# Transposing transfers for the context and second-norm rows of token tiles 0 to 2, output projections inside feed-forward products, and alternating PSUM banks

## Chip, cores, metric

One core of one Trainium2 chip. The metric is the device time of one launch in microseconds, the median of several runs. The profile is one execution of the same program, taken by the hardware profiler; its durations belong to that execution.

## What is computed

16 items x[512, 512] go through a transformer layer with 16 heads of 32 and a hidden width of 2048:

```python
h = layernorm(x, gamma1, beta1)
Q, K, V = h @ Wq + bq, h @ Wk + bk, h @ Wv + bv      # split into 16 heads
attn = softmax(where(causal, Q @ K.T / sqrt(32), -inf))
x1 = x + (attn @ V) @ Wo + bo
h2 = layernorm(x1, gamma2, beta2)
x2 = x1 + gelu(h2 @ W1 + b1) @ W2 + b2
return x + gate * (x2 - x)                            # one gate per item
```

## The kernel before

Each item has four token tiles of 128 rows. A matrix product in full precision is made of three fp16 products: every operand is split into a high and a low half (ScalarE, ACT here, casts the high half; VectorE, DVE here, subtracts it to give the low half), and TensorE (PE) multiplies high by high, high by low and low by high. Items are pipelined. For item i PE goes through three stages: `project(i)` makes the query, key and value products (units of 12 matmuls; the first six units, `EARLY`, are made already during the attention of item i-1); `feed_1(i-1)` makes the hidden layer of the item before, 16 blocks, with the score products of item i for the row maxima between them; `attention(i)` goes through 47 steps. NG = 44 of these steps each take one group of heads of one token tile: step s makes the transposed scores of group s (`scores_t`, line 754 of the profile), a slice of filler matmuls (`dense`), and the values of group s-3 (lines 926 and 928). ACT makes exponentials and high halves in step s, POOL (GpSimd) masks, DVE makes the low halves of group s-2 in step s, and reads a row maximum per step up to 18.

The fillers are an order written out by `_jobs`, `QUOTA` and `FILLERS` (lines 103 to 107): "F" is `feed_2` of item i-1 (line 853, 48 matmuls for each token tile t), "W" the output projection `output` of item i (line 866, 12 matmuls for each of tiles 0 to 2), "Q" the units of item i+1 (line 804). `QUOTA` says how many F and W matmuls each step takes. Before the change the order is F0, W0, F1, W1, F2, W2, F3. Tile 3's projection and its norm fall in `tail_step`, inside `project(i+1)`: context turn after unit 6, projection after unit 7, turn of the second norm's rows after unit 10.

A projection needs the context with channels on partitions, and `feed_1` needs the rows of the second norm (`x1`, normalized in place) so. Both come from row tiles of 128 tokens. `side_turn` (PE) transposes such a tile by four matmuls against an fp32 identity (`turn`, line 735) into the bank `side_ps`, `high` (ACT, line 577) and `low` (DVE, line 1044) split it from PSUM into `h2_hi` and `h2_lo`. `CTX_AT` and `NORMS` say at which steps: context at 9, 18 and 32, second norm at 20, 30 and 44. The rows of the first norm go another way already: ACT casts the high half of the rows (line 563), DVE subtracts (line 1161), and SP (SyncE's queue) issues a transposing transfer of 128 rows by 1024 fp16 (`z_turn`, line 362) into `z_all`.

The PSUM banks `dense0` (`side_ps`) and `dense1` (`ff_ps`) hold turns and projections, and feed-forward tiles. `attention_rows` (DVE, line 1196) makes `att` from a projection, POOL adds the residual (`residual`, line 477, into `x1`) and a bias (`residual_bias`, line 471, onto `att`), DVE forms statistics (lines 1076, 1080), POOL the inverse deviation (lines 463, 466), DVE the norm (line 1084) and the new base rows (`base_rows`, line 1202). `output_rows` (DVE, line 1209) makes `out_sb`, which SP stores (line 367), and then SP loads the base tile again (line 379).

SP works in order. In `steps(i)` it takes `z_turn`, loads, guard rows (line 373) and `rows_out` of output tiles 0 to 2; at the border to the next item, `iteration(i)`, it issues 12 stack transfers of queries (`stack_parts(i, 0)`, line 352, which waits for all transposed scores of the item before), `rows_out` of output tile 3, and 12 stack transfers of keys:

```python
def iteration(i):
    stack_parts(i, 0)
    if i > 1:
        rows_out(i - 1, TT - 1)
    stack_parts(i, 1)
    steps(i)
```

Of the kernel before, what the change touches and what calls it, by code (L numbers as in the profile page):

```python
# [18 lines left out]
ALU = mybir.AluOpType  # L19
# [55 lines left out]
def feed_uses(j):  # L75
# [24 lines left out]
CTX_AT = {0: 9, 1: 18, 2: 32}  # L100


_jobs = [(kind, t, n) for t in range(TT) for kind, count in (("F", F_MMS), ("W", W_MMS if t < TT - 1 else 0))
         for n in range(count)]
# [14 lines left out]
W_DONE = [sum(e < s for e in W_EVAC) for s in range(STEPS)]  # L119
_W_STEPS = [s for s in range(STEPS) if any(x[0] == "W" for x in FILLERS[s])]  # L120


NORMS = {("h2", 0): (16, 18, 20), ("h2", 1): (27, 28, 30), ("h2", 2): (40, 42, 44)}
# [30 lines left out]
_ORDER = [("ctx", TT - 1), ("h2", TT - 1)] + [job for jobs in SIDE for job in jobs]  # L154
LAST_SIDE = _ORDER[-1]


def on_trans(job):
    return job[1] == TT - 1
# [18 lines left out]
def build(nc, x, gate, wq, bq, wk, bk, wv, bv, wo, bo, w1, b1, w2, b2, gamma1, beta1, gamma2, beta2, out):  # L178
# [10 lines left out]
    with ExitStack() as ctx:  # L189
# [32 lines left out]
        h2_hi, h2_lo = sb("h2_hi", [P, DK, T], F16), sb("h2_lo", [P, DK, T], F16)  # L222
# [9 lines left out]
        out_sb = sb("out_sb", [P, C])  # L232
# [6 lines left out]
        ones = out_sb[:, 0:P]  # L239
# [13 lines left out]
        setup = out_sb[:, P:]  # L253
# [15 lines left out]
        side_ps, ff_ps = dense_ps  # L269
# [24 lines left out]
        side_filled, side_high, side_low = sem("side_filled"), sem("side_high"), sem("side_low")  # L294
        p_filled, p_high, p_low = sem("p_filled"), sem("p_high"), sem("p_low")
# [45 lines left out]
        def _(sp):  # L341
# [39 lines left out]
            def steps(i, first=False):  # L381
# [169 lines left out]
        def _(act):  # L551
            def high(i, job):

                act.wait_ge(side_filled, side(i, job) + 1)
                high_of(*job, trans_ps[0] if on_trans(job) else side_ps)

            def z_rows_high(i, t):
# [5 lines left out]
                act.activation(z_parts(t)[:, 0], xn[:, t % 2], ACT.Copy).then_inc(zrow_high, 1)  # L563

# [87 lines left out]
            def context_copy(i, qt, part):  # L652
# [3 lines left out]
                if part == 0 and n:  # L656
                    act.wait_ge(side_filled, side(i, ("ctx", (qt - 1) % TT)) + 1)
# [3 lines left out]
            def attention(i, first):  # L661
                for s in range(STEPS):
# [6 lines left out]
                    for job in SIDE[s]:  # L669
                        high(i, job)  # L670
# [61 lines left out]
        def _(pe):  # L732
# [110 lines left out]
            def feed_2(f, t, n):  # L843
# [104 lines left out]
            def attention(i, first):  # L948
# [5 lines left out]
                for s in range(STEPS):  # L954
# [8 lines left out]
                    for job in SIDE[s]:  # L963
# [68 lines left out]
        def _(dve):  # L1032
# [359 lines left out]
```

## Time and profile before

| | |
|---|---|
| time of the runs | median 2765.69 us of 3 (2763.86 to 2767.27) |
| the profiled execution | 2762.72 us, of which span 2761.0 us |
| PE busy | 2631.6 us, 95% of the span |
| DVE, ACT, POOL busy | 1928.6 us (70%), 1410.9 us (51%), 654.8 us (24%) |

The span is the time from the first to the last instruction on the core; the execution's own time has a little around it. "Busy" is the union of the times of an engine's instructions. A matmul's duration reaches from its start to its modelled end and overlaps the next one, so PE's durations don't add up; what a group of matmuls takes of PE is read from the starts.

### The profile page before, as it was taken

To read this page: it belongs to the slowest core of one execution; us is meant where nothing else is said; L and a number is where in the kernel's file an instruction comes from. 1 tells how busy PE (TensorE), PEld (TensorE's weight loads), DVE (VectorE), ACT (ScalarE), POOL (GpSimd) and SP (SyncE) were. 2 spreads that over 40 slices of the span, in tenths; PEclk is the share of its full clock that TensorE was granted. 3 is DMA by queue.
4 is the path that set the end of the run, shared out by engine and by line. 5 is a ranking of instruction groups with operands and counts; after the bars stand their busy time and mean duration, and the time that the engine had idled before them with its cause. 6 is when DMAs were issued, how large, how long until landed. Compare 5 with 4: busy or idle time off the path is not lost.

```text
span 2761.0 us, 50562 instructions
## 1 busy us (share of the span) xinstructions
PE 2631.6 (95%) x19262; PEld 1427.7 (52%) x19262; DVE 1928.6 (70%) x4272; ACT 1410.9 (51%) x2339; POOL 654.8 (24%) x1310
## 2 busy tenths in 40 slices
PE   7858999999999999999999999999999999999989
PEld 5534554555555455555545555554555555455544
DVE  3575867778686776868677685867768686776852
ACT  3384463736546373654637355463735546273641
POOL 1232131312213132221313222131322213132220
PEclk9658999999999999999999999999999999999999
DMA  4412112031211202121120212112031211303000
GB/s 128 102 62 54 32 47 54 24 71 31 70 32 43 58 24 70 32 66 36 40 62 24 70 32 63 38 34 67 19 75 32 62 39 31 71 17 77 25 16 16
DMA packets 209537, 134.38 MB, mean 49 GB/s; under 512 B 86928, under 2 KB 179088, under 8 KB 208784
## 3 DMA queue, kind: packets, MB, share of 16 engines
q1 hardware_dynamic: 203616, 129.56, 18.7%
q8 instruction: 152, 2.49, 0.4%
q10 hardware_dynamic: 5680, 1.60, 0.3%
q14 instruction: 89, 0.73, 0.1%
HBM read 46.69 MB, written 16.78 MB: 23 GB/s over the span
## 4 chain that ended last, share of the span: by engine, by line
PE 84%; DVE 8%; ACT 3%; issue 2%; POOL 1%; ACTq 1%; SPq 0%; DMA 0%; POOLq 0%; DVEq 0%
PE dense L839 23%; PE dense L853 19%; PE score L804 17%; PE trans L754 4%; PE dense L866 4%; PE value L926 3%; PE score L898 3%; DVE score L1177 2%; DVE pt_lo L1057 2%; PE score L904 2%; PE trans L839 2%; PE trans L866 2%; PE value L928 1%; PE dense L735 1%; PE score L909 1%
## 5 line engine op out<-in xcount | busy, mean ns | idle before, releaser
L620 ACT ACTIVATE probs<-trans,small 128x512 f32<-128x512 f32 (+1 forms) x704 | 518.8, 739 | 354.6 <-PE trans L754 302.0
L1057 DVE TENSOR_TENSOR pt_lo<-probs,pt_hi 128x512 f16<-128x512 f32 (+1 forms) x704 | 486.9, 695 | 238.8 <-PE value L928 186.2
L853 PE MATMUL dense<-w_hi,g_all 128*128 128x512 f16 x2048 | 648.7, 379 | 2.5 <-DVE out_sb L1209 2.5
L497 POOL TENSOR_SCALAR_AFFINE_SELECT probs<-probs 128x128 f32<-128x128 f32 (+2 forms) x704 | 293.2, 418 | 1042.1 <-ACT probs L620 1041.4
L610 ACT ACTIVATE probs<-dense,b,small 128x512 f32<-128x512 f32 x240 | 186.7, 778 | 488.6 <-PE dense L839 488.6
L573 ACT ACTIVATE pt_hi<-probs 128x512 f16<-128x512 f32 (+1 forms) x704 | 408.7, 581 | 22.1 <-POOL probs L497 16.8
L853 PE MATMUL dense<-w_lo,g_all 128*128 128x512 f16 x1024 | 387.8, 379 | 0.0
L839 PE MATMUL dense<-h_hi,w_hi 128*128 128x512 f16 x960 | 364.7, 380 | 1.4 <-DVE h_lo L1044 1.4
L839 PE MATMUL dense<-h_hi,w_lo 128*128 128x512 f16 x960 | 364.6, 380 | 0.0
L839 PE MATMUL dense<-h_lo,w_hi 128*128 128x512 f16 x960 | 364.5, 380 | 0.0
L1177 DVE CUSTOM_DVE_ANT_0 score<-score,mask_wide 128x512 f32<-128x512 f32 (+1 forms) x512 | 317.1, 632 | 41.2 <-PE score L898 39.0
L853 PEld LDWEIGHTS dense<-w_hi,g_all 128*128 128x128 f16 x2048 | 195.2, 97 | 180.8 <-DVE out_sb L1209 4.0
L804 PE MATMUL score<-z_all,w_hi 128*128 128x512 f16 x960 | 287.1, 380 | 0.0
L926 PE MATMUL value<-v_all,pt_hi 128*128 128x66 f16 x2560 | 243.0, 193 | 31.1 <-DVE pt_lo L1057 28.4
L754 PE MATMUL trans<-stacks 98*128 98x128 f16 x2560 | 263.6, 222 | 2.6 <-ACT probs L620 2.6
L926 PEld LDWEIGHTS value<-v_all,pt_hi 128*128 128x128 f16 x2560 | 204.8, 99 | 114.9 <-DVE pt_lo L1057 32.7
L928 PE MATMUL value<-v_all,pt_lo 128*128 128x34 f16 x2560 | 233.6, 181 | 0.0
L928 PEld LDWEIGHTS value<-v_all,pt_lo 128*128 128x128 f16 x2560 | 175.8, 97 | 79.1 <-issue 0.3
L1091 DVE SCALAR_TENSOR_TENSOR g_all<-score,bs_qk,g_all 128x512 f16<-128x512 f32 x120 | 90.1, 751 | 163.6 <-ACT g_all L583 163.4
L898 PE MATMUL score<-stacks 96*128 96x512 f16 (+1 forms) x512 | 176.4, 363 | 27.6 <-DVE rmax L1177 26.4
L1129 DVE SCALAR_TENSOR_TENSOR g_all<-probs,scale,g_all 128x512 f16<-128x512 f32 x256 | 192.2, 751 | 9.1
L754 PEld LDWEIGHTS trans<-stacks 98*128 98x128 f16 x2560 | 174.5, 98 | 42.9 <-issue 3.4
(188 smaller groups left out, 3968.6 us busy)
## 6 DMA issues: line engine op xcount, KB each, us to landing
stacks<-g_all SPq DMA_DIRECT2D x384, 128.0 KB, 2.4
xn<-in_x SPq DMA_DIRECT2D x64, 256.0 KB, 2.9
out<-out_sb SPq DMA_DIRECT2D x64, 256.0 KB, 2.0
base<-in_x SPq DMA_DIRECT2D x60, 256.0 KB, 2.9
g_all<-in_L_cond_W SPq DMA_DIRECT2D x4, 2048.0 KB, 8.9
stacks<-max_rows SPq DMA_DIRECT2D x128, 4.0 KB, 1.8
base<-in_x ACTq DMA_DIRECT2D x2, 512.0 KB, 5.4
stacks<-in_L_cond_Wq SPq DMA_DIRECT2D x1, 1024.0 KB, 8.3
```

The source lines that it names most:

```text
L497: pool.affine_select(out=own, in_=own, compare_op=ALU.is_ge, fill=0.0, base=0, pattern=[[0, heads], [1, P]], channel_multiplier=-1).then_i ...
L573: act.activation(pt_hi[:, g % 3, 0:width], probs[:, g % 3, 0:width], ACT.Copy).then_inc(p_high, 1)
L620: act.activation(probs[:, g % 3, 0:width], trans_ps[g % 2][:, 0:width], ACT.Exp, bias=log_p, scale=exp_scale).then_inc(exp_done, 1)
L754: last = pe.matmul(trans_ps[g % 2][:, b * P:(b + 1) * P], stacks[0:GUARD_ROW + 2, 1, j, dt, kt * P:(kt + 1) * P], stacks[0:GUARD_ROW + 2, ...
L804: mm = pe.matmul(ps[:], a, b, start=(step == 0), stop=(step == UNIT_MMS - 1))
L839: last = pe.matmul(ps[:], ws[:, k, j * P:(j + 1) * P], hs[:, k], start=(k == 0 and n == 0), stop=(k == DK - 1 and n == 2))
L853: mm = pe.matmul(ff_ps[:], gsrc[:, j, t * P:(t + 1) * P], wsrc[:, j], start=(n == 0), stop=(n == F_MMS - 1))
L898: pe.matmul(ps[:, 0:width], stacks[0:GUARD_ROW, 0, j, dt, qt * P:(qt + 1) * P], stacks[0:GUARD_ROW, 1, j, dt, 0:width], start=True, stop=True,
L926: pe.matmul(ps[:, h], pt_hi[:, g % 3, b], v_all[:, kt, h0 + a], start=(h == 0 and kt == 0), stop=False, skip_group_check=True)
L928: last = pe.matmul(ps[:, h, 0:DH + 2], pt_lo[:, g % 2, b], v_all[:, kt, h0 + a, 0:DH + 2], start=False, stop=(h0 + a == whole.stop - 1 and ...
L1057: dve.tensor_tensor(pt_lo[:, g % 2, 0:width], probs[:, g % 3, 0:width], pt_hi[:, g % 3, 0:width], ALU.subtract).then_inc(p_low, 1)
L1177: dve.tensor_tensor_reduce(row, row, mask_wide[:, T - width:T], 1.0, LOWEST, ALU.add, ALU.max, rmax[:, qt % 2, j, dt:dt + 1]).then_inc(max ...
```

## The change

- Context rows and second-norm rows of tiles 0 to 2 no longer pass PE. ACT casts them (`row_high`) and DVE subtracts (`row_low`) into a new tile `row_parts`, and SP issues a transposing transfer (`row_turn`) into `h2_all`, which holds `h2_hi` and `h2_lo` together. `ROW_AT` sets the steps: ACT at 8, 17, 32 for the context, 22, 36, 45 for the second norm; DVE and SP one step later. `row_parts` is one buffer: each cast waits until the transfer before it has landed.
- The projection of tile t starts after the first 10 matmuls (`W_AFTER`) of feed-forward tile t+1. First steps of W0 to W2: 12, 24 and 37 (11, 22 and 35 before); their evacuations 15, 27 and 40 (14, 25 and 38 before). The statistics, norm and base steps of the second norm move with them.
- Feed-forward tiles alternate between the two dense banks, and a projection uses the bank of its own feed-forward tile. PE's waits are set anew for that.
- The tile `out_sb` is gone: output rows are written to `att`. `attention_rows` waits for the store of the output row of the same tile of the item before.
- Setup values that lay in `out_sb` lie in parts of `w2_lo` and `h2_all`.

The diff, cut to its core (no assertions, no blank lines):

```diff
@@ -97,11 +97,13 @@
-CTX_AT = {0: 9, 1: 18, 2: 32}
-_jobs = [(kind, t, n) for t in range(TT) for kind, count in (("F", F_MMS), ("W", W_MMS if t < TT - 1 else 0))
-         for n in range(count)]
+W_AFTER = 10
+_w_jobs = [[]] + [[("W", t, n) for n in range(W_MMS)] for t in range(TT - 1)]
+_f_jobs = [[("F", t, n) for n in range(F_MMS)] for t in range(TT)]
+_jobs = [job for fs, ws in zip(_f_jobs, _w_jobs) for job in fs[:W_AFTER] + ws + fs[W_AFTER:]]
@@ -116,29 +118,27 @@
-W_DONE = [sum(e < s for e in W_EVAC) for s in range(STEPS)]
-_W_STEPS = [s for s in range(STEPS) if any(x[0] == "W" for x in FILLERS[s])]
-NORMS = {("h2", 0): (16, 18, 20), ("h2", 1): (27, 28, 30), ("h2", 2): (40, 42, 44)}
+NORMS = {("h2", t): (e + 2, e + 4, e + 5) for e, t in W_EVAC.items()}
-SIDE = [[] for _ in range(STEPS)]
-for _t in range(TT - 1):
-    SIDE[CTX_AT[_t]].append(("ctx", _t))
-for _tile, _at in NORMS.items():
-    SIDE[_at[2]].append(_tile)
-CTX_TURN = {t: s for s in range(STEPS) for kind, t in SIDE[s] if kind == "ctx"}
-W_START = {t: min(s for s in _W_STEPS if any(x[:2] == ("W", t) for x in FILLERS[s])) for t in range(TT - 1)}
+ROW_AT = {8: ("ctx", 0), 17: ("ctx", 1), 22: ("h2", 0), 32: ("ctx", 2), 36: ("h2", 1), 45: ("h2", 2)}
+ROW_JOBS = [ROW_AT[s] for s in sorted(ROW_AT)]
+W_START = {t: min(s for s in range(STEPS) if any(x[:2] == ("W", t) for x in FILLERS[s])) for t in range(TT - 1)}
@@ -229,14 +230,14 @@
-out_sb = sb("out_sb", [P, C])
+row_parts = sb("row_parts", [P, 2, C], F16)
-ones = out_sb[:, 0:P]
+ones = w2_lo[:, FJ - 1, C // 2:].bitcast(F32)
@@ -309,12 +312,25 @@
+def turned(i, job):
+    kind, t = job
+    return (ctx_turned if kind == "ctx" else h2_turned), 16 * ((TT - 1) * i + t + 1)
+def ff_bank(t):
+    return dense_ps[(t + 1) % 2]
+def w_bank(i, t):
+    return ff_bank(t) if i else dense_ps[0]
@@ -362,9 +378,16 @@
+def row_turn(i, job):
+    kind, t = job
+    sp.wait_ge(rows_low, row_count(i, job))
+    sp.dma_start_transpose(h2_all[:].rearrange("p s k t -> p (s k) t")[:, :, t * P:(t + 1) * P],
+                           row_parts[:].rearrange("p s c -> p (s c)")).then_inc(turned(i, job)[0], 16)
-    sp.dma_start(out_rows[f, t], out_sb[:]).then_inc(stored, 16)
+    sp.dma_start(out_rows[f, t], att[:]).then_inc(stored, 16)
@@ -397,6 +420,8 @@
+if s - 1 in ROW_AT:
+    row_turn(i, ROW_AT[s - 1])
@@ -561,6 +586,18 @@
+def row_high(i, job):
+    kind, t = job
+    if kind == "ctx":
+        act.wait_ge(ctx_ready, VP * (TT * i + t + 1))
+    else:
+        act.wait_ge(h2_ready, TT * i + t + 1)
+    n = ROW_JOBS.index(job)
+    if n or i:
+        act.wait_ge(*turned(i if n else i - 1, ROW_JOBS[n - 1]))
+    rows = ctx_rows if kind == "ctx" else x1
+    act.activation(row_parts[:, 0], rows[:], ACT.Copy).then_inc(rows_high, 1)
@@ -654,7 +691,10 @@
 if part == 0 and n:
-    act.wait_ge(side_filled, side(i, ("ctx", (qt - 1) % TT)) + 1)
+    if qt:
+        act.wait_ge(rows_low, row_count(i, ("ctx", qt - 1)))
+    else:
+        act.wait_ge(side_filled, side(i, ("ctx", TT - 1)) + 1)
@@ -824,14 +864,16 @@
+pe.wait_ge(*turned(f, ("h2", TT - 2)))
-    elif j == 1:
+    elif j == 0:
+        pe.wait_ge(att_ready, TT * f + TT - 1)
@@ -846,11 +888,15 @@
+elif n == 0 and t == 1:
+    pe.wait_ge(gelu_done, FJ * (f + 1))
 elif n == 0:
-    pe.wait_ge(out_ready, TT * f + t + 1)
+    pe.wait_ge(out_ready, TT * f + t)
+    if f + 1 < B:
+        pe.wait_ge(att_ready, TT * (f + 1) + t - 1)
-mm = pe.matmul(ff_ps[:], gsrc[:, j, t * P:(t + 1) * P], wsrc[:, j],
+mm = pe.matmul(ff_bank(t)[:], gsrc[:, j, t * P:(t + 1) * P], wsrc[:, j],
@@ -858,9 +904,16 @@
 if n == 0:
-    pe.wait_ge(side_low, side(i + (t == TT - 1), ("ctx", t)) + 1 + (
-        sum(map(len, SIDE[CTX_TURN[t] + 1:W_START[t]])) if t < TT - 1 else 0))
+    if t == TT - 1:
+        pe.wait_ge(side_low, side(i + 1, ("ctx", t)) + 1)
+    else:
+        pe.wait_ge(*turned(i, ("ctx", t)))
+        if i:
+            pe.wait_ge(out_ready, TT * (i - 1) + t + 2)
+        elif t:
+            pe.wait_ge(att_ready, t)
+        else:
+            pe.wait_ge(qkv_low, QKV)
@@ -960,14 +1013,6 @@
-for job in SIDE[s]:
-    if job == ("ctx", 0):
-        pe.wait_ge(qkv_low if first else gelu_done, QKV if first else FJ * i)
-    else:
-        pe.wait_ge(side_low, side(i, job))
-    if W_DONE[s]:
-        pe.wait_ge(att_ready, TT * i + W_DONE[s])
-    side_turn(i, job, side_ps)
@@ -1047,7 +1092,12 @@
-    low_of(*job, trans_ps[0] if on_trans(job) else side_ps)
+    low_of(*job, trans_ps[0])
+def row_low(i, job):
+    dve.wait_ge(rows_high, row_count(i, job))
+    rows = ctx_rows if job[0] == "ctx" else x1
+    dve.tensor_tensor(row_parts[:, 1], rows[:], row_parts[:, 0], ALU.subtract).then_inc(rows_low, 1)
@@ -1193,6 +1243,8 @@
+if i:
+    dve.wait_ge(stored, 16 * (TT * (i - 1) + t + 2))
@@ -1204,9 +1256,9 @@
-dve.wait_ge(base_ready, TT * (f + 1))
+dve.wait_ge(base_ready, TT * (f + 1) + (t if f + 1 < B else 0))
-dve.scalar_tensor_tensor(out_sb[:], ff_ps[:], gate_before, base[:, t], ALU.mult,
+dve.scalar_tensor_tensor(att[:], ff_bank(t)[:], gate_before, base[:, t], ALU.mult,
```

## Rows read from the trace of the kernel before

**Rows 1.** The page, part 1: busy us (share of the span) and instructions of each engine.

```profile
PE 2631.6 (95%) x19262; PEld 1427.7 (52%) x19262; DVE 1928.6 (70%) x4272; ACT 1410.9 (51%) x2339; POOL 654.8 (24%) x1310
```

**Rows 2.** Stretches: length; busy PE, PEld, DVE, ACT, POOL; PE clock; DMA share; GB/s.

```profile
1547.84:1709.28 161.44, 158.67 (x1189) 85.14 (x1188) 117.35 (x262) 84.93 (x142) 39.46 (x80) 1.00 0.19 47
1611.00:1646.00 35.00, 33.35 (x317) 19.48 (x318) 32.11 (x88) 26.17 (x49) 14.76 (x30) 1.00 0.05 16
140.00:240.00 100.00, 57.57 (x525) 38.31 (x524) 70.11 (x134) 71.98 (x108) 37.09 (x52) 0.63 0.13 43
```

**Rows 3.** Timeline of PE: start us, us, engine, line, operation, count; two turns.

```profile
1625.25 0.60 PE L735 MATMUL dense<-ident,ctx_rows 128*128 128x128 f32 x4
1625.69 0.59 PE L853 MATMUL dense<-w_hi,g_all 128*128 128x512 f16 x2
...
1669.97 0.38 PE L853 MATMUL dense<-w_hi,g_all 128*128 128x512 f16 x1
1670.48 0.63 PE L735 MATMUL dense<-ident,ctx_rows 128*128 128x128 f32 x4
1670.94 0.38 PE L853 MATMUL dense<-w_lo,g_all 128*128 128x512 f16 x1
```

**Rows 4.** Line 735, one of its groups: duration ns least/median/largest, first and last start.

```profile
L735 PE MATMUL dense<-ident,ctx_rows x192: 272/273/448, 139.6 to 2633.3; 128*128 128x128 f32 x192
```

**Rows 5.** Who waited for whom, PE, whole span: us in total, times, longest us.

```profile
PE dense L853 <- DVE out_sb L1209: 2.5, 3, 0.8
```

**Rows 6.** Groups of instructions by form, DVE: busy us, mean ns, idle before.

```profile
L1044 DVE TENSOR_TENSOR h_lo<-dense,h_hi 128x512 f16<-128x512 f32 x96 | 65.5, 682 | 0.0
...
L1161 DVE TENSOR_TENSOR pt_lo<-xn,pt_lo 128x512 f16<-128x512 f32 x32 | 21.9, 684 | 0.0
```

**Rows 7.** DMA issues by tile: count, KB each, median us from issue to landing.

```profile
out<-out_sb SPq DMA_DIRECT2D x64, 256.0 KB, 2.0
base<-in_x SPq DMA_DIRECT2D x60, 256.0 KB, 2.9
g_all<-in_L_cond_W SPq DMA_DIRECT2D x4, 2048.0 KB, 8.9
...
z_all<-pt_hi SPq DMA_TRANSPOSE x32, 3.1
```

**Rows 8.** Timeline of SP's queue at the border between two items.

```profile
1693.53 7.94 SPq L352 DMA_DIRECT2D stacks<-g_all  x12
...
1703.18 0.43 SPq L379 DMA_DIRECT2D base<-in_x  x1
1708.23 7.87 SPq L352 DMA_DIRECT2D stacks<-g_all  x12
1724.00 1.27 SPq L362 DMA_TRANSPOSE z_all<-pt_hi  x1
```

**Rows 9.** Timelines of DVE, POOL and PE at the same border.

```profile
1699.24 0.75 DVE L1091 SCALAR_TENSOR_TENSOR g_all<-score,bs_qk,g_all 128x512 f16<-128x512 f32 x1
...
1709.32 0.75 DVE L1196 SCALAR_TENSOR_TENSOR att<-trans,small,bo_row 128x512 f32<-128x512 f32 x1 [1.12 <-PE trans L866]
...
1710.16 1.26 POOL L477 TENSOR_TENSOR x<-base,att 128x512 f32<-128x512 f32 x1 [15.33 <-DVE att L1196]
...
1714.40 0.56 POOL L466 TENSOR_TENSOR small<-small,c_half 128x1 f32<-128x1 f32 x1
...
1716.40 0.54 DVE L1084 TENSOR_SCALAR x<-x,mv,small 128x512 f32<-128x512 f32 x1
...
1717.00 0.66 PE L735 MATMUL trans<-ident,x 128*128 128x128 f32 x4
...
1721.66 0.23 PE L904 MATMUL score<-stacks 96*128 96x128 f16 x1 [0.95 <-DVE v_all L1094]
```

**Rows 10.** Timelines of DVE and PE, steps 10 and 12 of one item.

```profile
1626.60 0.69 DVE L1057 TENSOR_TENSOR pt_lo<-probs,pt_hi 128x512 f16<-128x512 f32 x1 [0.45 <-PE value L928]
...
1630.31 0.33 PE L754 MATMUL trans<-stacks 98*128 98x128 f16 x3
```

More of the change, by code:

```diff
@@ L129 @@
 BASE_AT = {at[2]: t for (kind, t), at in NORMS.items() if kind == "h2"}
-assert all(NORMS["h2", t][0] >= e + 2 for e, t in W_EVAC.items()) and sorted(STATS_AT) == list(STATS_AT)
-SIDE = [[] for _ in range(STEPS)]
-for _t in range(TT - 1):
-    SIDE[CTX_AT[_t]].append(("ctx", _t))
-for _tile, _at in NORMS.items():
-    SIDE[_at[2]].append(_tile)
-assert max(map(len, SIDE)) == 1 and not any(SIDE[s] for s in _W_STEPS)
-assert not any(SIDE[s] and SIDE[s + 1] for s in range(STEPS - 1))
-CTX_TURN = {t: s for s in range(STEPS) for kind, t in SIDE[s] if kind == "ctx"}
-W_START = {t: min(s for s in _W_STEPS if any(x[:2] == ("W", t) for x in FILLERS[s])) for t in range(TT - 1)}
+ROW_AT = {8: ("ctx", 0), 17: ("ctx", 1), 22: ("h2", 0), 32: ("ctx", 2), 36: ("h2", 1), 45: ("h2", 2)}
+ROW_JOBS = [ROW_AT[s] for s in sorted(ROW_AT)]
+W_START = {t: min(s for s in range(STEPS) if any(x[:2] == ("W", t) for x in FILLERS[s])) for t in range(TT - 1)}
+for _s, (_kind, _t) in ROW_AT.items():
+    if _kind == "ctx":
+        assert max(s for s, x in CTX_EVAC.items() if x == (_t, VP - 1)) < _s and _s + 4 <= W_START[_t]
+    else:
+        assert NORMS["h2", _t][1] < _s and all(t != _t + 1 or _s + 1 < e for e, t in W_EVAC.items())
+for _e, _t in F_EVAC.items():
+    assert _t in (0, TT) or max(s for s, t in BASE_AT.items() if t == _t - 1) < _e < min(
+        [e for e, t in W_EVAC.items() if t == _t] + [STEPS + 3]) - 2
 assert all(f < w for f, w in zip(F_EVAC, W_EVAC))
@@ L153, with row_count @@
 SPLIT_2 = {STAT_2 + 2 + n: k for n, k in enumerate(QUARTERS)}
[L154 to L159, printed above, removed]
+_ORDER = [("ctx", TT - 1), ("h2", TT - 1)]
 def side(i, job):
     return len(_ORDER) * i + (TT - 2) + _ORDER.index(job)
+def row_count(i, job):
+    return len(ROW_JOBS) * i + ROW_JOBS.index(job) + 1
 def z_count(i, t):
@@ L221, in build @@
         z_hi, z_lo = z_all[:, 0], z_all[:, 1]
-        h2_hi, h2_lo = sb("h2_hi", [P, DK, T], F16), sb("h2_lo", [P, DK, T], F16)
+        h2_all = sb("h2_all", [P, 2, DK, T], F16)
+        h2_hi, h2_lo = h2_all[:, 0], h2_all[:, 1]
         v_all = sb("v_all", [P, TT, NH, VW], F16)
@@ L252, in build @@
         bs_qk = sb("bs_qk", [P, 2, DK])
-        setup = out_sb[:, P:]
+        setup = h2_all[:, 0, 0, T - P:T].bitcast(F32)
         sq_w = setup[:, 0:16].rearrange("p (m k) -> p m k", m=4)
@@ L268, in build @@
         dense_ps = [bank("dense0"), bank("dense1")]
-        side_ps, ff_ps = dense_ps
+        ff_ps = dense_ps[1]
         cols_in, x_first = sem("cols_in"), [sem("x_first0"), sem("x_first1")]
@@ L294, in build @@
         side_filled, side_high, side_low = sem("side_filled"), sem("side_high"), sem("side_low")
+        rows_high, rows_low = sem("rows_high"), sem("rows_low")
+        ctx_turned, h2_turned = sem("ctx_turned"), sem("h2_turned")
         p_filled, p_high, p_low = sem("p_filled"), sem("p_high"), sem("p_low")
@@ L554, in high @@
                 act.wait_ge(side_filled, side(i, job) + 1)
-                high_of(*job, trans_ps[0] if on_trans(job) else side_ps)
+                high_of(*job, trans_ps[0])
             def z_rows_high(i, t):
@@ L668, in attention @@
                         unit_high(i + 1, UNIT_EVAC[s])
-                    for job in SIDE[s]:
-                        high(i, job)
+                    if s in ROW_AT:
+                        row_high(i, ROW_AT[s])
                     if s + 1 in CTX_EVAC and s + 1 < STEPS:
@@ L860, in output @@
                 if n == 0:
-                    pe.wait_ge(side_low, side(i + (t == TT - 1), ("ctx", t)) + 1 + (
-                        sum(map(len, SIDE[CTX_TURN[t] + 1:W_START[t]])) if t < TT - 1 else 0))
+                    if t == TT - 1:
[6 more added lines that the diff above has]
+                            pe.wait_ge(att_ready, t)
+                        else:
+                            pe.wait_ge(qkv_low, QKV)
                 k = n // 3
@@ L872, in dense @@
                     if kind == "W":
-                        output(i, t, n, side_ps)
+                        output(i, t, n, w_bank(i, t))
                     elif kind == "Q" and not first and i + 1 < B:
@@ L962, in attention @@
                     dense(i, first, jobs[:half])
-                    for job in SIDE[s]:
-                        if job == ("ctx", 0):
-                            pe.wait_ge(qkv_low if first else gelu_done, QKV if first else FJ * i)
-                        else:
-                            pe.wait_ge(side_low, side(i, job))
-                        if W_DONE[s]:
-                            pe.wait_ge(att_ready, TT * i + W_DONE[s])
-                        side_turn(i, job, side_ps)
                     dense(i, first, jobs[half:])
@@ L1276, in attention @@
                         unit_low(i + 1, UNIT_EVAC[s])
-                    if s > 0:
-                        for job in SIDE[s - 1]:
-                            low(i, job)
+                    if s - 1 in ROW_AT:
+                        row_low(i, ROW_AT[s - 1])
                     if s in CTX_EVAC:
@@ L1282, in attention @@
                     if s in W_EVAC:
-                        attention_rows(i, W_EVAC[s], side_ps)
+                        attention_rows(i, W_EVAC[s], w_bank(i, W_EVAC[s]))
                     if s in STATS_AT:
```

## The prediction

> **What bounds the kernel now.** I read the page's engine shares first: PE is busy 95% of the span, DVE 70%, ACT 51% [rows 1]. Then the stretch of one whole item in the middle of the run, from 1547.84 us to the same product of the next item at 1709.28 us: 161.44 us, of which PE is busy 158.67, at granted clock 1.00 (the 2.4 GHz level), DVE 117.35 and ACT 84.93 [rows 2]. Fifteen of the sixteen items run like that. So whatever PE no longer issues comes off the time one for one, unless a new wait is put into PE's stream. In item 0 it is otherwise: from 140 to 240 us PE is busy 57.57 of 100 us at a granted clock of 0.63, ACT 71.98 and DVE 70.11 [rows 2], and there PE's work is mostly not on the path.
>
> **The turns that go.** In each item six turns (context and second-norm rows, tiles 0 to 2) leave PE, four transposing matmuls each. The timeline shows what one costs PE's stream: the turn begins at 1625.25 us and the next product at 1625.69 us, so 0.44 us [rows 3]. Four of the other five read the same to 0.01 us. The sixth, context tile 2, costs more: the product before it begins at 1669.97 us and is followed after 0.22 us, so PE is free at 1670.19, the turn begins at 1670.48 and the next product at 1670.94 [rows 3]: 0.75 us, as PE stood still for context rows. Per item 5 x 0.435 + 0.75 = 2.93 us, for 15 items 43.9 us.
>
> One matmul of the turn lasts 0.273 us from start to end [rows 4], and 24 of those would be 6.6 us per item, 98 us in all; but they overlap, four of them take 0.44 us, so the pitch is what counts. The Trainium skill, "TensorE: Matmul & The Clock Gate", section "Part 4: PE-mode transpose", gives about 275 ns for a 128x128 transpose inside a kernel; the duration here agrees, and by it taken as a cost the sum would be -98 instead of -43.9.
>
> **What takes their place.** ACT still makes six high halves per item, now from SBUF rows. DVE's six low halves took 0.682 us from PSUM [rows 6]; the same instruction on SBUF rows, which the first norm already uses, takes 0.684 [rows 6]. DVE's total stays; I cost these at nothing. Their cover is the idle share of both engines. It is thin in one place: from 1611 to 1646 us DVE is busy 32.11 of 35 us and PE 33.35 [rows 2]. Two turns leave that stretch, 0.87 us; PE's length becomes 34.1 us and DVE's work is still below it. So nothing is given back there, with 0.87 us per item as the other end.
>
> Banks that alternate between feed-forward tiles take away the wait of a tile's first product for the output row before it. It only shows after the last item: 2.5 us in three waits [rows 5]. In the steady items the output projection covered it. So -2.5 us. For item 0 the six turns are about 5 us of half-clock PE, of which I take 1 (ends: nothing and 5).
>
> **New waits, one by one.** (a) Context tile 0: ACT casts at step 8, DVE subtracts at step 9, SP then issues the transfer, and PE's projection starts near the end of step 12. DVE waits 0.45 us at step 10 until 1626.60 us [rows 10]; the subtraction fills that gap and ends about 1626.7. A transposing transfer lands 3.1 us after its issue [rows 7], so at 1629.9, or 1631.1 if its 1.27 us on SP [rows 8] came on top. PE's step 12 begins at 1630.31 us [rows 10], less 0.44 for the turn gone, and its fourth filler, the first that needs the rows, is about 0.9 us in: 1630.8. Cost zero; the other end is 0.3. Tiles 1 and 2 have seven and five steps, of about 2 us.
> (b) Context rows are reused only after DVE's subtraction. The next copy into them is two ACT steps later. Zero.
> (c) The att tile now also carries the output rows, so the attention rows of tiles 0 to 2 wait for a store that was issued four or more steps before; a store lands in 2.0 us [rows 7]. Zero.
> (d) The border between items. The transfer of second-norm tile 2 stands at the end of SP's steps, **ahead** of the 12 stack transfers of queries, the store of output tile 3, the reload of base tile 3 and the 12 stack transfers of keys. Now the first twelve start at 1693.53 us and take SP 7.94 us, base is issued at 1703.18, the second twelve at 1708.23 [rows 8]. After the change SP must wait for the last low half. DVE makes it right behind the subtraction of product unit 5, which starts at 1699.24 us and lasts 0.75 [rows 9]: 0.68 more and 0.43 less for the turn gone gives 1700.2. Then 1.3 us for the transfer, 7.9 for the twelve: store at 1709.6, base at 1710.0, the second twelve 1710.4 to 1718.3 instead of 1708.23 to 1716.1.
> Who waits: the attention rows of tile 3, on DVE at 1709.32 us now [rows 9], wait for the store (1709.6 + 2.0 = 1711.6) and end at 1712.4. The residual on POOL (1710.16 us, 1.26 us [rows 9]) waits for base: 1710.0 + 2.9 [rows 7] = 1712.9, ends 1714.2. POOL's bias follows, as long again, to 1715.45, then the deviation, 0.8 us with its last part the 0.56 of [rows 9], to 1716.3; DVE's norm of 0.54 us [rows 9] ends 1716.9 and PE's turn of tile 3 can start. It starts at 1717.00 us now [rows 9]; with 0.43 less it would at 1716.5. So PE stands 0.5 us at 14 borders; I take 0.55, 7.7 us. The ends: nothing (an earlier landing) and 2 us each, 28 us, if store and reload land as late as 4 to 5 us behind the twelve. The second twelve end 2.2 us later on SP; the first score products of the next item, which need them, come some 1.5 us after that end, and the second of these waits 0.95 us until 1721.66 for DVE anyhow [rows 9], which covers a slip of that size. Zero, with 1 us per border as the other end.
>
> **Sum.** -43.9 - 2.5 - 1 + 7.7 = -39.7 us, against the profiled execution's own 2762.72 us (span 2761.0): 2723.0. The median of the runs, 2765.69, lies 3.0 above that execution, so 2726 us. A measurement of this kernel can tell about 0.2%, 5.5 us, from no change.
>
> **Rivals.**
> R1, **the border costs more**: SP's queue is late at every border, and the chain store, base, residual, norm has no slack left. For it: the norm of tile 3 ends at 1716.94 us now and PE turns its rows at 1717.00 [rows 9]. Against: stores land in 2.0 and reloads in 2.9 us in the median [rows 7]. At 2 us each: -47.4 + 28 = -19.4, so 2746 us.
> R2, **DVE becomes the bound from step 3 to 19** and PE gives back the two turns that lie there: 0.87 x 15 = 13 us, so 2739 us. For it: 32.11 of 35 us [rows 2]. Against: DVE waits for PE in that stretch, e.g. 0.45 us [rows 10].
> R3, **slower**: the transfers land too late. Place: the first product of the projection of tile 0, and PE, which works in order, holds scores and values behind it. The room is 4.1 us from issue (1626.7 to 1630.8), so the price is landing minus 4.1 us per item, and it outweighs 2.93 from a landing of 7.0 us on. The weight transfers show what a slow one takes here, 8.9 us [rows 7]: 4.8 us for tile 0, about 2 for tile 2 (SP issues it at about 1673, PE wants it near 1680), 6.8 an item; with it -47.4 + 7.7 + 15 x 6.8 = +62, so 2828 us. Against it: 64 transposing transfers of the same shape in this trace, median 3.1 us. The Trainium skill, "VectorE: DVE Perf Modes", section "The three transpose paths", gives 1309 ns for a 128x128 block through the DMA crossbar against 390 on TensorE. An estimate from that page, eight blocks one behind the other, is 10.5 us, and by that rule the change would lose still more than by 8.9; the trace does not agree with blocks in single file.
> R4, **nothing**: PE's freed time turns into waits for ACT or DVE of equal length, 2765 us. Against: PE is idle under 3 us of an item now (161.44 - 158.67), so DVE and ACT keep up with it nearly everywhere.
>
> **Chances.** My forecast 0.60, own range 2715 to 2738; R1 0.17; R2 0.11; R3 0.08; R4 0.04. R1 and R2 are still faster than before, so faster 0.88, same 0.04, slower 0.08. The range: down to no stall at the border and more won in item 0 (-47.4 - 4, about 2714), up past R1 to 2751; R3, R4 stay outside.
>
> **What would show it.** After the change the item is 158.5 to 159.1 us instead of 161.44; PE's busy time falls by some 42 us; the transposing transfers number 160 with a landing near 3.1 us; PE does not wait ahead of the projections (the line that is now 866); at the border the reload of base is issued some 10 us after the transfer of tile 2, and PE waits about 0.5 us ahead of the turn of second-norm tile 3; no wait of PE for output rows at the end. I would be wrong if PE waited for stack transfers at an item's first score, if PE's waits for row maxima grew by as much as the turns gave, or if transfers landed above 5 us.

## The result and the profile after

The changed kernel takes 2797.99 us (median of 4 runs, 2796.45 to 2802.32); before stood at 2764.78 us beside it (4 runs, 2762.67 to 2767.27). The ratio is 1.0119, 95% interval 1.0103 to 1.0135: slower by 33 us, where 40 us less was forecast. The profiled execution has a span of 2797.2 us against 2761.0, so the traces show 36.2 us to explain.

Part 1 of the page of after, then who PE waited for (us in total, times, longest):

```profile
PE 2611.6 (93%) x18878; PEld 1389.5 (50%) x18878; DVE 1917.5 (69%) x4272; ACT 1407.6 (50%) x2339; POOL 663.3 (24%) x1310
```

```profile
PE trans L775 <- DVE x L1134: 38.9, 15, 5.3
...
PE score L944 <- POOL max_cols L514: 22.8, 16, 1.9
...
PE score L957 <- DVE v_all L1144: 13.4, 16, 1.0
PE score L844 <- DVE v_all L1144: 8.0, 10, 1.6
...
PE dense L919 <- DMA h_all<-row_parts: 1.1, 1, 1.1
```

Against [rows 1], PE has 384 matmuls fewer and is busy 20.0 us less, but idle 185.6 us instead of 129.4. The 56.2 us of new idle time have three names. The same list of before had 5.3 us for the turn of second-norm tile 3 (one wait, at the end) and 4.8 for the guard's product; now they are 38.9 and 22.8. The query and value products wait 8.0 us for a low half of the values. 33.6 + 18.0 + 8.0 = 59.6, less the 2.5 us of [rows 5], which are gone, is 57.1. Smaller ones partly cancel: the waits for low halves of the probabilities grew by 7.3 us, and waits of turns for context and norm rows, 5.9, are gone. No transposing transfer is among them, but for one wait of 1.1 us.

By place, the turn of second-norm tile 3 of the first item starts at 267.93 us instead of 263.95, 4.0 later, before any border has stalled. The 14 items after it take 163.8 us each instead of 161.5, 32.6 in all, where 158.5 to 159.1 was forecast, and the rest is 0.4 shorter. The stretch of item 0 that [rows 2] show for before reads, in after:

```profile
140.00:240.00 100.00, 55.35 (x488) 35.10 (x487) 71.66 (x133) 72.52 (x106) 39.58 (x52) 0.59 0.22 59
```

The border between two items, SP's queue (start, us, engine, line, operation), the counterpart of [rows 8]:

```profile
1721.40 1.23 SPq L385 DMA_TRANSPOSE h_all<-row_parts  x1
1722.74 8.49 SPq L368 DMA_DIRECT2D stacks<-g_all  x12
1731.27 0.61 SPq L390 DMA_DIRECT2D out<-att  x1
1731.92 0.43 SPq L402 DMA_DIRECT2D base<-in_x  x1
1732.40 8.12 SPq L368 DMA_DIRECT2D stacks<-g_all  x12
```

DVE, POOL and PE there, the counterpart of [rows 9]:

```profile
1734.16 0.75 DVE L1248 SCALAR_TENSOR_TENSOR att<-trans,small,bo_row 128x512 f32<-128x512 f32 x1 [5.45 <-DMA out<-att]
...
1740.77 0.55 DVE L1134 TENSOR_SCALAR x<-x,mv,small 128x512 f32<-128x512 f32 x1 [0.45 <-POOL small L491]
```

```profile
1736.88 1.26 POOL L502 TENSOR_TENSOR x<-base,att 128x512 f32<-128x512 f32 x1 [18.82 <-DMA base<-in_x]
```

```profile
1735.57 0.60 PE L844 MATMUL score<-w_hi,z_all 128*128 128x512 f16 x2 [0.59 <-DVE v_all L1144]
1741.37 1.11 PE L775 MATMUL trans<-ident,x 128*128 128x128 f32 x4 [3.04 <-DVE x L1134]
```

DMA issues of this border alone, 1722 to 1745 us (count, KB, median us from issue to landing), then the same view of two borders of before, 1693 to 1718 us and 1532 to 1556 us:

```profile
stacks<-g_all SPq DMA_DIRECT2D x24, 128.0 KB, 3.5
out<-att SPq DMA_DIRECT2D x1, 256.0 KB, 2.8
base<-in_x SPq DMA_DIRECT2D x1, 256.0 KB, 4.8
h_all<-row_parts SPq DMA_TRANSPOSE x1, 3.1
```

```profile
stacks<-g_all SPq DMA_DIRECT2D x24, 128.0 KB, 2.4
out<-out_sb SPq DMA_DIRECT2D x1, 256.0 KB, 4.3
base<-in_x SPq DMA_DIRECT2D x1, 256.0 KB, 4.5
```

```profile
out<-out_sb SPq DMA_DIRECT2D x1, 256.0 KB, 2.0
base<-in_x SPq DMA_DIRECT2D x1, 256.0 KB, 2.9
```

The chain is the one that the prediction drew: store, attention rows, reload, residual, deviation, norm, turn. The residual starts when the reload lands (1736.88), the norm ends at 1741.32 and PE, free since 1738.33, has stood for 3.04 us. The forecast was 0.5. Over the 14 borders of after the reload landed in 3.0 to 5.3 us, 4.3 in the mean, with everyone waiting. Over the same 14 of before it was 2.7 to 4.5, with a median of 3.0, unseen, because nobody waited for it; the border of the second fence is the slowest of them, the third fence an ordinary one. So the 2.9 us of [rows 7] was right for the border as it stood before. What changed is what stands behind the reload in the queue: the second twelve start 0.5 us after it now (1731.92 and 1732.40), and 5.0 us after it before (1703.18 and 1708.23 [rows 8]). The run f2 below tests this.

Stretches of after (length; busy PE, PEld, DVE, ACT, POOL; PE clock; DMA share; GB/s):

```profile
1735.00:1740.00 5.00, 2.76 (x12) 1.09 (x12) 2.29 (x6) 1.20 (x2) 2.96 (x4) 1.00 1.18 190
1740.00:1745.00 5.00, 3.63 (x13) 1.96 (x14) 2.94 (x7) 0.60 (x1) 0.92 (x2) 0.66 0.58 98
```

Behind the idle time the granted clock drops, to 0.66 over five microseconds, a stretch partly at the 1.2 GHz level; the turn takes 1.11 us instead of 0.66. It fell so at 9 of the 14 borders, with gaps of 2.1 to 3.4 us, and not at the other five, with gaps of 1.5 to 2.3; at the nine together, 34 us were at the lower level. Between 1710 and 1720 us of before it was 1.00, and it fell at no border there.

The guard, in the item before that border, on POOL and PE:

```profile
1662.67 1.26 POOL L496 TENSOR_TENSOR att<-att,b_row 128x512 f32<-128x512 f32 x1
1664.06 0.42 POOL L488 TENSOR_TENSOR small<-mv,small 128x1 f32<-128x1 f32 x1
1664.56 0.57 POOL L491 TENSOR_TENSOR small<-small,c_half 128x1 f32<-128x1 f32 x1
1665.09 0.71 POOL L522 TENSOR_SCALAR_AFFINE_SELECT probs<-probs 128x128 f32<-128x128 f32 x1
1665.78 0.55 POOL L511 TENSOR_SCALAR neg_max<-rmax 128x16 f32<-128x16 f32 x1
...
1666.86 0.35 POOL L514 TENSOR_TENSOR max_cols<-neg_max,max_cols 128x16 f16<-128x16 f32 x1
```

```profile
1667.35 0.22 PE L944 MATMUL score<-ident_h,max_cols 128*32 128x128 f16 x1 [1.38 <-POOL max_cols L514]
```

The last row maximum is ready on DVE at 1665.10 us, 0.7 before POOL takes it up. The output projection is evacuated a step later, and its bias and deviation with it; so POOL comes without a pause from them to the guard's values of tile 3, which PE awaits.

### The profile page after: what moved, and what is told of

It is laid out like the page before. It is cut to its first block, busy times and chain, and to the rows that moved or that the text cites. A ratio compares the mean times of both kernels' runs of the same rounds, so it can differ in the third digit from the quotient of the medians.

```text
span 2797.2 us, 50044 instructions
## 1 busy us (share of the span) xinstructions
PE 2611.6 (93%) x18878; PEld 1389.5 (50%) x18878; DVE 1917.5 (69%) x4272; ACT 1407.6 (50%) x2339; POOL 663.3 (24%) x1310
## 4 chain that ended last, share of the span: by engine, by line
PE 70%; DVE 9%; POOL 6%; SPq 5%; issue 4%; ACT 3%; DMA 2%; ACTq 1%; POOLq 0%; DVEq 0%
PE dense L881 22%; PE dense L899 16%; PE score L844 9%; PE trans L794 4%; SPq L368 4%; PE dense L919 4%; PE score L951 3%; PE value L979 2%; DMA base<-in_x 2%; DVE score L1227 2%; DVE pt_lo L1107 2%; PE score L957 2%; PE trans L881 1%; POOL small L491 1%; PE value L981 1%
## 5 line engine op out<-in xcount | busy, mean ns | idle before, releaser
L1107 DVE TENSOR_TENSOR pt_lo<-probs,pt_hi 128x512 f16<-128x512 f32 (+1 forms) x704 | 470.7, 669 | 235.4 <-PE value L981 178.3
L881 PE MATMUL dense<-h_all,w_hi 128*128 128x512 f16 x1920 | 572.7, 380 | 1.4 <-DVE h_all L1089 1.4
L881 PE MATMUL dense<-h_all,w_lo 128*128 128x512 f16 x960 | 364.6, 380 | 0.0
L881 PEld LDWEIGHTS dense<-h_all,w_hi 128*128 128x128 f16 x1920 | 183.5, 98 | 194.8 <-issue 2.2
```

Of the source, the lines that this page charges most:

```text
L881: last = pe.matmul(ps[:], ws[:, k, j * P:(j + 1) * P], hs[:, k], start=(k == 0 and n == 0), stop=(k == DK - 1 and n == 2))
L1107: dve.tensor_tensor(pt_lo[:, g % 2, 0:width], probs[:, g % 3, 0:width], pt_hi[:, g % 3, 0:width], ALU.subtract).then_inc(p_low, 1)
```

## Experiments

Spans, PE's busy and idle time (span less busy), from the profiled executions:

| kernel | median, us | span | PE busy | PE idle |
|---|---|---|---|---|
| before | 2764.78 | 2761.0 | 2631.6 | 129.4 |
| after | 2797.99 | 2797.2 | 2611.6 | 185.6 |
| b1, before with a late queue | 2838.56 | 2836.6 | 2653.8 | 182.8 |
| e1, store and reload first | 2758.53 | 2758.7 | 2599.9 | 158.8 |
| e2, transfer behind them | 2737.74 | 2736.2 | 2592.2 | 144.0 |
| e4, output tile 3 elsewhere | 2807.3 | 2811.4 | 2621.4 | 190.0 |
| f1, products in the gap | 2784.91 | 2783.5 | 2632.3 | 151.2 |
| f2, second twelve wait | 2792.2 | 2792.2 | 2602.8 | 189.4 |
| b3, before, turned twice | 2796.59 | 2797.1 | 2675.4 | 121.7 |
| e5, e2 and statistics later | 2724.66 | 2726.0 | 2592.9 | 133.1 |
| g1, e5 and bias later | 2714.45 | 2713.9 | 2590.8 | 123.1 |

**e1: after, with store and reload ahead of both groups of stack transfers.**

```diff
 def iteration(i):
-    stack_parts(i, 0)
     if i > 1:
         rows_out(i - 1, TT - 1)
+    stack_parts(i, 0)
     stack_parts(i, 1)
```

> The changed kernel, but at the border between items SP issues the store of output tile 3 and the reload of base tile 3 ahead of both groups of 12 stack transfers. Theory Q (queue order): the loss is the chain transfer of tile 2, 12 stack transfers, store and base reload, residual, norm, PE's turn of tile 3; it costs about 4.6 us at each of 14 borders, so this kernel takes about 2798 - 60 = 2738 us and PE's 39 us of waits ahead of the turn of the norm's rows fall to under 8. Rival S (the transposing transfers themselves slow their neighbours): nothing changes, 2795 to 2800 us. Rival P (the loss lies inside the attention, in the projections' place and POOL's work): under 10 us of gain.

Measured 2758.53 us (9 runs, 2747.28 to 2761.01), ratio to before 0.9972 (0.996 to 0.9983). PE's waits:

```profile
PE score L957 <- issue: 28.0, 15, 2.8
...
PE trans L775 <- DVE x L1134: 5.3, 1, 5.3
```

The wait for the norm is gone to what before had. 28.0 us of another come in its place, at the next item's first scores, which need the key stacks that are now issued last. PE waits until 1722.57 us there, 2.0 after SP has issued the last of the 24 (1720.58). So SP's order is the cause of the wait for the norm, as theory Q has it, but the time is 20 us above its 2738: this is the wrong end to take the time from.

**e2: after, with the transfer of second-norm tile 2 behind store and reload, ahead of the second twelve.**

```diff
-if s - 1 in ROW_AT:
+if s - 1 in ROW_AT and ROW_AT[s - 1] != ROW_JOBS[-1]:
     row_turn(i, ROW_AT[s - 1])
...
     rows_out(i - 1, TT - 1)
+row_turn(i - 1, ROW_JOBS[-1])
 stack_parts(i, 1)
```

> The changed kernel, but the transposing transfer of second-norm tile 2 is issued behind the 12 stack transfers of queries and the store and reload, so that these stand where they stood before. Theory Q: 2798 - 60 = 2738 us, as with the store first; the first stack transfers start some 5 us earlier against PE's projection of tile 3 than in the changed kernel. Rival S: the transfer now stands beside the second twelve and the feed-forward input waits for it, 2795 us or more. If the kernel with the store first gains and this one does not, it is only the twelve transfers between that count.

Measured 2737.74 us (4 runs, 2736.31 to 2737.95), ratio 0.99 (0.9886 to 0.9915). Its waits:

```profile
PE score L946 <- POOL max_cols L516: 22.8, 16, 1.9
...
PE trans L777 <- DVE x L1136: 5.3, 1, 5.3
```

One transfer of 1.3 us in another place of the queue is worth 60 us. With it the kernel beats before by 27. The matmuls are those of after, yet PE is busy 19.4 us less (2592.2 against 2611.6), and the granted clock falls at none of the 14 borders. At half the clock, 34 us can make at most 17 us of longer matmuls; the other 2.4 are not the clock's, and no run says whose. Against before, the 384 matmuls fewer are 39.4 us of busy time.

**b1: before, with SP waiting for output tile 3 ahead of the first twelve.** No transposing transfer is added; the queue is merely late.

```diff
 def iteration(i):
+    if i > 1:
+        sp.wait_ge(out_ready, TT * (i - 1) + 1)
     stack_parts(i, 0)
```

> The kernel before, with no transposing transfer of rows and all six turns on PE; only SP waits, before the 12 stack transfers of queries, until the output rows of tile 3 are made (about 9 us later than now). Theory Q: this alone makes the border late as in the changed kernel, though the output tile is its own: 3 to 4.5 us at 14 borders, 2765 + 42 to 63 = 2807 to 2828 us. Rival S and rival T (the shared att tile makes the attention rows wait for the store): no change, 2763 to 2768 us.

Measured 2838.56 us (4 runs, 2837.47 to 2839.18), ratio 1.0266 (1.0249 to 1.0283), above either expectation. The wait for the norm, and the DMA issues of one border, 1577 to 1600 us:

```profile
PE trans L737 <- DVE x L1086: 58.8, 15, 5.3
```

```profile
stacks<-g_all SPq DMA_DIRECT2D x24, 128.0 KB, 3.2
out<-out_sb SPq DMA_DIRECT2D x1, 256.0 KB, 2.9
base<-in_x SPq DMA_DIRECT2D x1, 256.0 KB, 5.2
```

That reload is the slowest of the run's 14, which take 4.3 us in the mean, as in after; here too the second twelve start 0.5 us behind it.
53.5 us of wait above before's 5.3, and 22.2 us more busy time for the same matmuls: 75.7, and the span grew by 75.6. The kernel before is as fragile at this place as the one after; long landings need no transposing transfer of rows.

**e4: after, with output tile 3 in a free part of `probs`, so that the attention rows of tile 3 don't wait for the store** (`out_tile(t)` is `probs[:, 2]` for tile 3, `att` otherwise; ACT also waits for that store before it writes this part of `probs` again, and PE's wait for `probs` does not grow: 2.7 us, 2.9 in after):

```diff
-if i:
+if i and t < TT - 1:
     dve.wait_ge(stored, 16 * (TT * (i - 1) + t + 2))
```

> The changed kernel, but the output rows of tile 3 go to a free third of the probabilities' buffer instead of att, so the attention rows of tile 3 no longer wait for the store. Theory Q: the reload of base lands later than the store (4.8 against 2.8 us after the issue) and holds the residual anyway, so only PE's 8 us of waits for the value unit 8 go: 2788 to 2794 us. Rival T (shared tile): the loss goes with it, 2735 to 2745 us.

Measured 2807.3 us (4 runs, 2805.44 to 2813.1), ratio 1.0157 (1.0141 to 1.0172): worse than after, and both expectations missed. The wait for `v_all` ahead of the products is gone, so that part came from DVE, which works in order and stood at the store. But the wait for the norm is 50.8 us in 15 times (38.9 in after): the reload ends last whatever the attention rows do (the residual starts 0.14 us after its landing at all 14 borders), and the norm ends 19.3 us behind the start of tile 2's transfer, as in after. PE only reaches its gap sooner, and stands 3.25 us instead of 2.40. The granted clock now falls at all 14 borders instead of 9, and busy time is 9.8 us up. Sharing `att` cost the 8.0 us of waits and not the wait for the norm; the reload did that.

**f2: after, with the second twelve issued only once the reload has landed.**

```diff
     rows_out(i - 1, TT - 1)
+    sp.wait_ge(res_in[1], 16 * TT // 2 * (i - 1))
 stack_parts(i, 1)
```

> The kernel after, and SP issues the second 12 stack transfers of a border only once the reload of base tile 3 has landed. It asks which transfers make store and reload land late. Theory B (those issued behind them, on the same DMA engines): the reload lands in about 3 us instead of 4.8, PE's wait for the norm falls from 38.9 to 10 to 15 us, and the second twelve start some 2.7 us later than after, which costs PE a wait at the next item's first scores of 1 to 2 us per item; time 2785 to 2800 us. Theory A (the twelve issued ahead, still under way): the reload lands 4.8 us late as before, PE's wait for the norm stays at 36 to 40 us, the second twelve start 4.5 us later, and their wait is 2.5 to 4 us per item on top; time 2830 to 2860 us.

Measured 2792.2 us (4 runs, 2791.15 to 2793.95), ratio 1.0098 (1.0083 to 1.0113). PE's waits, and the DMA issues of one border, 1720 to 1745 us:

```profile
PE score L958 <- issue: 31.0, 15, 3.4
...
PE trans L776 <- DVE x L1135: 25.4, 15, 5.3
```

```profile
out<-att SPq DMA_DIRECT2D x1, 256.0 KB, 2.8
base<-in_x SPq DMA_DIRECT2D x1, 256.0 KB, 3.1
```

At all 14 borders the reload landed in 2.8 to 3.4 us, 3.2 in the mean against 4.3 in after, with the same twelve just ahead of it: the transfers issued behind it had held it up. PE's wait per border falls by nearly as much, from 2.4 to 1.4 us. It does not fall to the 10 or 15 us in all of theory B, though the residual still starts as soon as the reload has landed: the rest comes from the reload's later issue and from the way behind it, which this run leaves as they were. The second twelve start 12.6 us behind the first instead of 9.7 (1720.89 and 1733.49 us; 1722.74 and 1732.40 in after), and the first scores wait 2 us an item.

**f1: after, with 12 products that nobody reads in PE's gap.**

```diff
 if j == TAIL_H2:
+    if i < B:
+        pe.wait_ge(att_ready, TT * i)
+        for _ in range(12):
+            pe.matmul(trans_ps[1][:], w_hi[:, 3, 0, 0:P], w_hi[:, 3, 1], start=True, stop=True)
     side_turn(i, ("h2", TT - 1), trans_ps[0])
```

> The kernel after, and PE fills its idle time at the border with 12 products of 128x512 whose result nobody reads, ahead of the turn of second-norm tile 3. Nothing of the computation is left out. Theory C: the idle time of about 3 us lets the clock fall to its 1.2 GHz level, and 23 us of the 36 are the time at that level beyond what the kernel before has; with work in its place the granted clock goes from 0.967 to 0.975 or more, the wait for the norm falls by about as much as the products take (some 35 us of work for nothing), and the time to about 2775 us (2770 to 2783). Rival: the clock of these microseconds matters to nothing that is on the path, as PE waits for the norm anyway; then 2795 to 2803 us, or more where the products themselves come too late.

Measured 2784.91 us (4 runs, 2783.35 to 2785.21), ratio 1.0064 (1.0049 to 1.0079). Its border:

```profile
1734.27 2.75 PE L822 MATMUL trans<-w_hi 128*128 128x512 f16 x12
```

```profile
1735.00:1740.00 5.00, 5.00 (x26) 2.35 (x25) 3.29 (x8) 0.67 (x2) 1.22 (x4) 1.00 0.79 138
1740.00:1745.00 5.00, 4.17 (x37) 2.58 (x37) 3.06 (x7) 2.78 (x4) 0.53 (x1) 1.00 0.00 0
```

The clock stays at 1.00 and the span is 13.7 us shorter for more work. PE's busy time is up 20.7, of which the added products are 15 x 2.6 = 39, so the rest takes some 18 us less, close to the 19.4 of e2, and the clock falls at none of the 14 borders. The time lies 2 us above the band of the expectation. By the Trainium skill, "TensorE: Matmul & The Clock Gate", section "Part 1: The HAM clock gate", an idle TensorE falls from 2.4 to 1.2 GHz; the trace agrees, with 0.66 behind 3.04 us of idle time and 1.00 where that time is filled.

**b3: before, with the six turns made twice,** to price a turn:

```diff
+if n < TT - 1:
+    for k in range(DK):
+        pe.transpose(ps[:, k * P:(k + 1) * P], rows[:, k * P:(k + 1) * P], ident[:])
 turn(ps, [rows[:, k * P:(k + 1) * P] for k in range(DK)], side_filled)
```

> The kernel before, in which PE turns each of the context and second-norm rows of tiles 0 to 2 twice: 24 more transposing matmuls per item, same result. By the price used in the prediction, 0.435 us for four, the time grows by 6 x 0.435 x 15 = 39 us in the steady items and by up to 3 in item 0, to 2804 to 2810 us. Rival: a matmul costs its duration of 0.273 us; then 24 x 0.273 x 15 = 98 us, 2863 us. Second rival: the turns lie partly in time in which PE waits anyway; then clearly less than 39, such as 20 us, 2785 us, and the gain of the change was less than the accounts say.

Measured 2796.59 us (4 runs, 2794.0 to 2798.91) beside 2767.41 for before, ratio 1.0104 (1.0088 to 1.0121). Medians give 29 us, the spans 36.1, PE's busy time 43.8; PE's waits shrink by 7.7 (the guard's from 4.8 to 1.6, for instance). So a turn takes the 0.44 us of PE that [rows 3] show, but a part of it lies in time in which PE would wait for row maxima: 0.40 us net by the spans, 0.32 by the medians. The two measures differ by the executions that were profiled: that of before (2762.72 us) lies 4.7 below the median here, that of this kernel 2.2 above its own. The time is below the 2804 to 2810 expected and above the 2785 of the second rival. The duration of 0.273 us per matmul is refuted as a price.

**e5: e2, with statistics and norm of second-norm tile 0 later.**

```diff
-NORMS = {("h2", t): (e + 2, e + 4, e + 5) for e, t in W_EVAC.items()}
+NORMS = {("h2", t): (e + 2 + 2 * (t == 0), e + 4 + (t == 0), e + 5 + (t == 0)) for e, t in W_EVAC.items()}
```

> The kernel of e2 (transfer of second-norm tile 2 behind the store and the reload, 2738 us), and the statistics and norm of second-norm tile 0 two and one steps later (at the distances of the evacuation 4, 5 and 6 instead of 2, 4 and 5). Theory G: PE's wait for row maxima at the guard, 22.8 us in 16 times after the change against 4.8 before, comes from POOL, which since the change makes the bias, deviation and guard values of one step one behind the other; with the deviation moved away the wait falls back to about 5 us and the time to 2720 us (2716 to 2724). Rival: DVE's reads of row maxima are late themselves at that step, because no turn delays PE any more; then the wait stays above 15 us and the time at 2732 to 2738.

Measured 2724.66 us (4 runs, 2724.37 to 2727.7), ratio 0.985 (0.9835 to 0.9865). The guard's wait fell from 22.8 to 11.0 us, half way between the two theories, and the time lies just above theory G's band. The trace says what holds the rest, on POOL, DVE and PE of one item:

```profile
1464.78 1.26 POOL L498 TENSOR_TENSOR att<-att,b_row 128x512 f32<-128x512 f32 x1
...
1467.21 0.57 POOL L513 TENSOR_SCALAR neg_max<-rmax 128x16 f32<-128x16 f32 x1 [0.60 <-DVE rmax L1229]
```

```profile
1464.11 0.55 DVE L1109 TENSOR_TENSOR pt_lo<-probs,pt_hi 128x384 f16<-128x384 f32 x1
...
1465.18 1.28 DVE L1109 TENSOR_TENSOR pt_lo<-probs,pt_hi 128x384 f16<-128x384 f32 x1
```

```profile
1468.70 0.22 PE L946 MATMUL score<-ident_h,max_cols 128*32 128x128 f16 x1 [0.62 <-POOL max_cols L516]
```

POOL now waits for DVE's last row maximum, and DVE was held up by one subtraction of 1.28 us beside POOL's bias. The same one takes 0.55 alone. The wait is shorter than in e2 because POOL no longer comes late; that DVE's statistics moved too is part of the edit.

**g1: e5, with that bias three steps later.**

```diff
-if s - 2 in W_EVAC:
+if W_EVAC.get(s - 2, 0):
     residual_bias(i, W_EVAC[s - 2])
+if W_EVAC.get(s - 5) == 0:
+    residual_bias(i, 0)
```

> The kernel of e5, in which POOL adds the bias to att of tile 0 three steps later, behind the guard's values of tile 3. In e5 the wait of PE at the guard (0.62 us at 1468.70 us) ends with DVE's last row maximum, and DVE has a 128x384 subtraction of 1.28 us beside POOL's bias (1464.78 us, 1.26) where the same one takes 0.55 elsewhere. Theory D: DVE is slowed by POOL's long operation; with the bias gone from there the wait falls from 11.0 to under 4 us and the time from 2725 to about 2717 us (2713 to 2721). Rival: DVE is late for its own work (row maxima and low halves); the subtraction stays long or another takes its place, and the time stays within 3 us of 2725.

Measured 2714.45 us (4 runs, 2711.96 to 2715.61) beside 2765.12 for before, ratio 0.9813 (0.9797 to 0.983). Of PE's list:

```profile
PE score L948 <- POOL max_cols L516: 1.7, 1, 1.7
```

And DVE's subtraction at that place:

```profile
1460.07 0.55 DVE L1111 TENSOR_TENSOR pt_lo<-probs,pt_hi 128x384 f16<-128x384 f32 x1
```

It is back at 0.55, with the bias away from it. The guard's wait is gone: 11.0 us to 1.7, and the span is 12.1 us shorter than that of e5. This is the fastest kernel of the study: 51 us below before and 84 below after, with the same arithmetic.

## Why the prediction was wrong

- **The turns, -43.9:** right as work of PE (39.4 us less busy time in e2, 43.8 more in b3). As time it was too much by a few us, since part of a turn covers waits for row maxima.
- **Banks, -2.5:** right; no wait for output rows at the end.
- **Item 0, -1: wrong in its sign.** It became 4.0 us longer. From 140 to 240 us the granted clock is 0.59 instead of 0.63 and PE is busy 55.35 us instead of 57.57. The prediction counted there only the PE work that goes. In e2 that turn starts as late (268.13 us), so it is not the order at the border; no run shows what it is, and the cause stays open.
- **Transposing transfers land in time (steps a to c, rival R3):** right for tiles 0 to 2. 96 of them, landing 3.1 us in the median, one wait of 1.1 us in all.
- **The border, step (d), +7.7: the step that failed, and by its size.** The mechanism, the order on SP and the chain were as written. But the price was 0.55 us for each of 14 borders, and the wait measured is 33.6 / 14 = 2.4 us. In the mean of the 14, counted from the start of tile 2's transfer: SP issues the reload after 10.45 us (9.8 in the prediction), it lands 4.26 later (2.9), the residual starts 0.14 behind that (nothing), and the norm ends 4.44 behind the residual's start (4.0; the deviation's last part took 1.02 us at the border shown, not the 0.56 of [rows 9]). So the norm ends after 19.3 us instead of 16.7, while PE is free after 16.9 instead of 16.3. The reload's landing is the largest term, 1.4 of the 2.6 us. It was mis-sized because 2.9 us holds for a reload that is followed by the twelve only after 5 us, and the prediction's own schedule has the second twelve 0.4 us behind it; f2 takes them away from there, and the reload lands in 3.2. Rival R1 named this border, but its 2 us, also the upper end kept in the sum, were too low as well.
- **Left out there, two further costs of the same stall:** 8.0 us of waits for the values' low half, queued on DVE behind the wait for the store (e4 removes them), while step (d) followed that wait only along the norm's chain; and 19.4 us of longer busy time, up to 17 of it the clock's. The three make 61.0 us, and e2, which removes all three with one moved transfer, has a span 61.0 us shorter.
- **Steps 3 to 19, "nothing is given back":** wrong by 18.0 us at the guard. The prediction weighed DVE's sum of busy time, and rival R2 was a DVE too busy. It was the order on POOL first (11.8 us, e5), then one DVE instruction slowed beside POOL (9.3 us, g1).

In busy and idle time of PE, -20.0 (-39.4 for the matmuls and +19.4 for their length) and +56.2 make +36.2, the growth of the span. What stays open is item 0, 2.4 us of the longer busy time, and why the landing varies from border to border with the same code (2.7 to 4.5 us for the reload in before).

## What to carry to other kernels

A transfer that is put ahead of others in a queue changes what stands next to them, so a landing time has to be taken from transfers with the same neighbours: here the reload's 2.9 us held with the next twelve 5 us behind it, and became 4.3 with them right behind it. Ask also who begins to wait once the slack is gone. The stall of PE cost more here than its length (33.6 us), as the matmuls behind it took longer (19.4) and DVE, which works in order, passed its wait on (8.0); moving one transfer gave all of it back. When steps shift by one, look at every in-order engine for what they now stand in front of.

## What the hardware showed

- A reload of 256 KB landed in 2.8 to 3.4 us, 3.2 in the mean, when the next transfers were held back until it had landed (f2), and in 3.0 to 5.3, 4.3 in the mean, with twelve 128 KB transfers within SBUF issued 0.5 us behind it on the same queue (after; b1 has 3.2 to 5.2, mean 4.3). Twelve ahead of it stood in all three.
- The clock granted to PE fell behind idle gaps of 2.1 to 3.4 us at 9 of 14 borders of after, and not behind five of 1.5 to 2.3 us; 34 us of the run went at the 1.2 GHz level. In e4, with gaps of 2.1 to 4.7 us, it fell at all 14. In f1, twelve products whose result is not used, put into the gaps of after, kept it at 1.00 at every border, and the span was 13.7 us shorter.
- A DVE subtraction with both operands in SBUF took 1.28 us instead of 0.55 while POOL added two 128x512 tiles, while DVE's reads of row maxima from PSUM kept their 0.69. The Trainium skill, "GPSIMD Engine Reference", section "1. Specifications", says that GpSimd shares its SBUF interfaces with VectorE and contends with instructions of two SBUF inputs; the trace agrees.
